# A four-block hybrid transformer on one core: seven banks for the first projections, later denominators, and row statistics on GpSimd in the rotary intervals

## What was changed

1. The first batch (j = -1) spreads its eight fills over `pm` and the six banks of `ring`, which no head uses yet. K is projected before Q. DVE splits Q (four operations on the whole row) while POOL splits K. The choice of the expert (`pick`, small operations of DVE and ACT) comes behind the start on both engines, and on SP the constants from `wo` on, `const_rows(RBF)` included, come behind the stores of the first records and the loads of the first three heads.
2. `gather` leaves more time between the steps of the denominators: 12 us to the reciprocal (4.5 before), 3 to `keep` (2), 4 to `spread` (3.5), 8 to `scale` (4.5).
3. In rotary intervals (12 to 15) POOL takes the means and deviations: it sums the two halves of each row's 128 columns into 64, those into 32, and so on to 1, scales, subtracts the mean into `xn`, squares, sums by halves again, and raises to -1/2. ACT then only scales `xn`. `squares`, where the sums go, is the third of the four tables, which rotary intervals don't use. The fills of rotary intervals stand 6 units apart instead of 9.

```diff
-APART = {MASKED: 3, RBF: 6, REL: 3, ROPE: 9}
+APART = {MASKED: 3, RBF: 6, REL: 3, ROPE: 6}
...
+def centred_by_pool(j):
+
+    return ROPE * B <= j < INTERVALS
...
     def norm(self, j, i, w, tick, steps):
 
-        for t in range(NT + 1):
-            self.at["stat" + w, j, i, t] = tick + t
-        tick = self.pool(("pool", j, "dev" + w, i), self.later(tick + NT, 1.0), 3.0)
+        if centred_by_pool(j):
+            for k, us in enumerate((2.9, 2.8, 2.2, 2.9, 1.9)):
+                tick = self.pool(("pool", j, "ln" + w, i, k), tick, us)
+        else:
+            for t in range(NT + 1):
+                self.at["stat" + w, j, i, t] = tick + t
+            tick = self.pool(("pool", j, "dev" + w, i), self.later(tick + NT, 1.0), 3.0)
...
-        at["recip", j, f] = self.later(base, 4.5)
-        at["keep", j, f] = self.later(at["recip", j, f], 2.0)
-        at["spread", j, f] = self.later(at["keep", j, f], 3.5)
+        at["recip", j, f] = self.later(base, 12.0)
+        at["keep", j, f] = self.later(at["recip", j, f], 3.0)
+        at["spread", j, f] = self.later(at["keep", j, f], 4.0)
...
-        return self.pool(("pool", j, "scale", f), self.later(at["spread", j, f], 4.5), 2.5)
+        return self.pool(("pool", j, "scale", f), self.later(at["spread", j, f], 8.0), 2.5)
...
+        def bank_of(name):
+
+            k = FILL[name] % 7
+            return pm if name[1] >= 0 or k == 0 else ring[:, k - 1]
...
             def filled(name):
 
-                if FILL[name] > 0:
+                if name[1] >= 0:
                     pe.wait_ge(s_pc, FILL[name])
+                elif name[2:] == (0, "va", 1):
+                    pe.wait_ge(s_pc, FILL["fill", -1, 0, "ta", 0] + 1)
+                elif name[3] != "ta":
+                    pe.wait_ge(s_pc, FILL["fill", -1, 0, "ta", name[4] % 2] + 1)
...
+                    if centred_by_pool(j):
+                        nc.scalar.activation(xn[:, t], xn[:, t], ACT.Identity, scale=rstd[:, 1, t:t + 1]).then_inc(ln[w]["xn"], 1)
+                        continue
...
+                    if i == 0:
+                        dve.wait_ge(s_pc, FILL["fill", j, i, "pr", 3] + 1)
+                        for e, (dst, source) in enumerate(((parts[:, 1, 0], proj[:, 1]), (work[:, 1], parts[:, 1, 0]),
+                                                           (parts[:, 1, 1], work[:, 1]), (parts[:, 1, 2], parts[:, 1, 1]))):
...
+            def sum_of(src):
+
+                n = C // 2
+                next_in_line(pool.tensor_tensor(squares[:, :, 0:n], src[:, :, 0:n], src[:, :, n:C], ALU.add))
+                while n > 1:
+                    n //= 2
+                    pool.wait_ge(s_ln, LN[0])
+                    next_in_line(pool.tensor_tensor(squares[:, :, 0:n], squares[:, :, 0:n], squares[:, :, n:2 * n], ALU.add))
+                pool.wait_ge(s_ln, LN[0])
...
+                sum_of(xb)
+                yield AT["pool", j, "ln" + w, count, 1]
+                next_in_line(pool.tensor_scalar(shift[:, 0], squares[:, :, 0], -1.0 / C, 1.0, ALU.mult, ALU.mult))
+                pool.wait_ge(s_ln, LN[0])
+                next_in_line(pool.tensor_tensor(xn[:, :, :], xb, shift[:, 0].unsqueeze(2).to_broadcast([P, NT, C]), ALU.add))
+                yield AT["pool", j, "ln" + w, count, 2]
+                pool.wait_ge(s_ln, LN[0])
+                next_in_line(pool.tensor_tensor(squares, xn[:, :, :], xn[:, :, :], ALU.mult))
+                yield AT["pool", j, "ln" + w, count, 3]
+                pool.wait_ge(s_ln, LN[0])
+                sum_of(squares)
```

More of the change, by code:

```diff
@@ L361, in pool_ops_to @@
 def pool_ops_to(i):
-    return sum(POOL_OPS[k // B] for k in range(i))
+    return sum(POOL_OPS[k // B] if k else 4 for k in range(i))
 class Steps:
@@ L725, in _ @@
             const1(bv[:, 3], rowb(a["L1_attn_b_bv"]))
+            start, finish = Steps(starts()), Steps(finishes())
+            start.go(-1)
+            sp.wait_ge(s_set, SETS)
+            for n in range(3):
+                load(n)
             for s, (w, bias) in enumerate((("L0_attn_a_Wo", "L0_attn_a_bo"), ("L0_attn_b_Wproj", "L0_attn_b_bproj"),
@@ L742, in _ @@
             const_rows(RBF)
-            start, finish = Steps(starts()), Steps(finishes())
-            start.go(-1)
-            sp.wait_ge(s_set, SETS)
-            for n in range(3):
-                load(n)
             for rd in ROUNDS.values():
@@ L1243, in statistics @@
             def statistics(name, w, count, b):
+                done = sum(not centred_by_pool(interval_of(f)) for f in range(count)) if w == "f" else count
                 for t in range(NT + 1):
@@ L1348, in finishes @@
                                           xb[:, 4 * h:4 * h + 4], ALU.add).then_inc(s_pc, 1)
[L1349 to L1351 removed]
+                    if not centred_by_pool(j):
+                        yield AT["statf", j, f, 0]
+                        dve.wait_ge(s_pc, FILL["fill", j, f, "wo", 1] + 1)
+                        yield from statistics(("statf", j, f), "f", f, b)
                     if not normalised_by_scalar(j):
@@ L1478, in deviation @@
+            def deviation(w, turn):
+                count = sum(not centred_by_pool(interval_of(f)) for f in range(turn)) if w == "f" else turn
                 pool.wait_ge(ln[w]["aggr"], NT * (count + 1))
```

129 lines of the change are left out of this document (84 added, 45 removed).

## The computation

```python
x = x + attn_a0(norm(x))   # masked softmax, keys k >= query
x = x + ffn0(norm(x))      # x @ W[idx] + b[idx], idx = argmax(logits + gumbel)
x = x + attn_b0(norm(x))   # weights exp(-sigma * |q - k|^2), no softmax
x = x + ffn0(norm(x))
x = x + attn_a1(norm(x))   # relative positions, _rel_shift, softmax
x = x + ffn1(norm(x))      # x @ weight.T + pooled @ disha
x = x + attn_b1(norm(x))   # rotary q and k, softmax
x = x + ffn1(norm(x))
```

## Baseline

| what | value |
|---|---|
| time of the runs | 2877.52, 2879.32 (median), 2900.76 us |
| the profiled execution | 2876.3 us, its span 2874.6 us |
| busy over the span | PE 93%, PEld 56%, DVE 73%, ACT 73%, POOL 29% |
| mean granted PE clock | 0.983 |
| moved by DMA | 250.62 MB, 87 GB/s in the mean |

### One profiled run, no edit

The page is one execution under the profiler, slowest core; times in us unless marked ns, Lnnn a source line. Parts: engine busy times, 40 slices in busy tenths (PEclk is TensorE's granted clock), DMA queues, the critical chain, the costliest instruction groups (busy, mean ns, idle before and its releaser), DMA issues.

```text
span 2874.6 us, 107108 instructions
## 1 busy us (share of the span) xinstructions
PE 2686.7 (93%) x43744; PEld 1607.1 (56%) x43744; DVE 2085.0 (73%) x5639; ACT 2107.1 (73%) x3765; POOL 827.9 (29%) x1493
## 2 busy tenths in 40 slices
PE   4999999999999999999999999899999999999995
PEld 2666665655556555666666666566544444444443
DVE  3888888722212238888888788788789989989993
ACT  1677776799999986666666666566677878878774
POOL 3212223322303423612622451251114131140111
PEclk9999999999999999999999999999999999999997
DMA  6333232343323442311421331231123223232221
GB/s 173 91 91 113 85 115 77 117 125 113 118 86 119 129 119 77 113 50 49 122 69 50 92 101 49 71 105 44 42 73 95 63 61 92 69 102 64 67 66 32
DMA packets 197778, 250.62 MB, mean 87 GB/s; under 512 B 48340, under 2 KB 113748, under 8 KB 197288
## 3 DMA queue, kind: packets, MB, share of 16 engines
q1 hardware_dynamic: 197288, 243.77, 28.9%
HBM read 133.28 MB, written 100.14 MB: 81 GB/s over the span
## 4 chain that ended last, share of the span: by engine, by line
PE 70%; DVE 18%; issue 5%; ACT 3%; SPq 2%; DMA 1%; POOL 1%; DVEq 0%; ACTq 0%; POOLq 0%
PE ppv L956 30%; DVE mx L1213 11%; PE ring L815 6%; PE ring L863 6%; PE ring L826 5%; PE ring L800 5%; PE ring L896 3%; PE pm L987 2%; DVE seen L1197 2%; DVE seen L1208 1%; ACT probs L1091 1%; PE ring L912 1%; PE pm L1040 1%; PE pm L972 1%; PE pm L1031 1%
## 5 line engine op out<-in xcount | busy, mean ns | idle before, releaser
L1091 ACT ACTIVATE probs<-ring 128x512 f32<-128x512 f32 (+1 forms) x3280 | 1972.6, 685 | 694.0 <-PE ring L815 320.7
L1213 DVE TENSOR_REDUCE mx<-ring 128x1 f32<-128x512 f32 (+2 forms) x2112 | 1289.7, 650 | 249.5 <-PE ring L863 90.8
L956 PE MATMUL ppv<-probs,values 128*32 128x128 f32 x30208 | 1156.4, 279 | 10.0 <-POOL probs L1467 3.0
L956 PEld LDWEIGHTS ppv<-probs,values 128*32 128x32 f32 x30208 | 798.5, 110 | 329.0 <-issue 173.1
L1208 DVE CUSTOM_DVE_ANT_0 seen<-ring,low_seen 128x512 f32<-128x512 f32 x576 | 392.6, 682 | 74.5 <-PE ring L863 74.2
L870 PE MATMUL ring<-kst,qst 48*128 48x512 bf16 (+1 forms) x1060 | 368.5, 395 | 42.8 <-DVE mx L1213 20.8
L826 PE MATMUL ring<-qst,kst 51*128 51x512 bf16 (+2 forms) x1092 | 353.6, 390 | 3.0 <-ACT probs L1091 1.7
L1437 POOL CAST mparts<-mall 128x8 bf16<-128x8 f32 x192 | 36.6, 191 | 891.8 <-DVE mall L1231 744.2
L863 PE MATMUL ring<-kst,qst 112*128 112x512 bf16 (+3 forms) x768 | 251.6, 328 | 11.8 <-DVE mx L1197 7.8
L815 PE MATMUL ring<-qst,kst 115*128 115x512 bf16 (+3 forms) x768 | 251.4, 327 | 0.0
L1467 POOL TENSOR_SCALAR_AFFINE_SELECT probs<-probs 128x512 f32<-128x512 f32 x128 | 81.3, 635 | 572.1 <-ACT probs L1091 353.6
(11 more groups left out here) (140 smaller groups left out, 2965.2 us busy)
## 6 DMA issues: line engine op xcount, KB each, us to landing
qst<-records_q SPq DMA_DIRECT2D x448, 96.0 KB
heads_out<-osb SPq DMA_DIRECT2D x256, 128.0 KB, 2.1
kst<-records_k SPq DMA_DIRECT2D x320, 96.0 KB
records_k<-parts SPq DMA_DIRECT2D x96, 256.0 KB, 3.3
records_q<-parts SPq DMA_DIRECT2D x96, 256.0 KB, 3.4
kst<-records_k SPq DMA_DIRECT2D x128, 102.0 KB
oT<-heads_out SPq DMA_DIRECT2D x64, 128.0 KB, 2.7
den<-inverses SPq DMA_DIRECT2D x48, 128.0 KB, 2.6
```

What stands on the lines that cost most here:

```text
L956: mm = pe.matmul(ppv[32 * g:32 * g + 32, c:c + P], values[:, (n // H) % 2, v:v + 32], src[:, at * P:(at + 1) * P], start=u == 0 and qt < 4 ...
L1091: nc.scalar.activation(probs_of(rd.n, u), src, ACT.Exp, scale=1.0 if rd.s == RBF else SCALE).then_inc(s_exp, 1)
L1213: ins = dve.tensor_reduce(mx[:, slot, to:to + 1], bank[:, at * P:(at + nt) * P], AX.X, ALU.max)
```

## On the chip

Faster: a run takes 1.4% less time than it did.

The changed kernel takes 2841.4 us (median of 4 runs, 2839.3 to 2843.0); the kernel before, run beside it, 2883.2 us (4 runs, 2877.5 to 2900.8). The ratio is 0.9861, with a 95% interval of 0.9825 to 0.9896. Forecast were 2846 us and a range of 2830 to 2867. The profiled execution took 2840.0 us with a span of 2838.2, against 2876.3 and 2874.6: 36.4 us less of span, where the prediction's sum was 32.0. The total is right, and partly by luck: of its three parts the start and the denominators came out near the forecast, the means gave 7.0 us more than forecast for other reasons than it names, and falls of the clock in two masked intervals took 4.1 of that back.

A forecast was written before the change was run, and what follows sets the result against it. PE was taken to bound the masked, RBF and relative stages, DVE the rotary stage until PE takes over. Terms 0 - 13.9 - 18.1 = -32.0 from 2876.3 gave 2844.3 profiled, 2846 us median; range 2830 to 2867.

The forecast's parts named there:

- the first rival: Rotary stage: PE takes over as the bound, so the means give only 3 us; 2860 us in all, chance 0.22.
- Part 1, the start: Before the first head: row maxima start 10 us earlier, but SP's issuing sums to 66.3 us against 66.16; gain 0.
- both stand behind the same SP: Start: the first scores need the maxima row's DMA and the constants, both queued on SP; gain 0.
- The third rival: Start: PE's clock rises 12 us later, up to 6 us, plus 2 for the row; 2854 us, chance 0.08.
- Part 2, the denominators: RBF and relative intervals: later reciprocal and product save 2, 4.2 and 7.7 us; -13.9, bounds -18 and -6.
- masked intervals: 0: Masked intervals: later denominators gain 0, as PE's loss there is to the maxima row behind SP's gathering.
- Part 3, the means: Rotary intervals: means and deviations on POOL, fills packed; -5.2 us per full interval, -2.5 the last; -18.1, bounds -29 and +1.
- A pair costs what the statistics row says: Rotary intervals: 16 statistics and aggregation pairs of 0.281 us leave DVE, 4.5 us an interval.
- With PE kept fed both should go: -3.5: Rotary intervals: slow clock behind two blocks of statistics, about 2.5 and 1 us, goes; -3.5 us per full interval.
- I take +2.8: Rotary fills 6 units apart instead of 9 leave PE less slack: +2.8 us an interval, bounds 0 and +6.
- the second rival: Rotary stage: fills cost nothing more, a further slow stretch goes; -8 us per full interval, 2834 us, chance 0.12.
- rival 4: Rotary intervals: POOL's chain is late, a normalisation 8 us longer, ACT and PE wait; 56 us, 2900 us, chance 0.06.

The follow-up runs named there:

- experiment 3: The kernel before with only the rotary means and deviations on GpSimd, fills 9 units apart and denominators early: 2848.2 us, ratio 0.9913.
- experiment 6: The changed kernel with the late constants dealt out in the loop, one to a unit from the first head on: 2833.2 us, ratio 0.9853.
- experiment 5: The changed kernel with its rotary fills 9 units apart again instead of 6: 2836.5 us, ratio 0.9863.
- experiment 8: The kernel before, reciprocals early, with only POOL's product behind the eight normalisations in relative intervals: one execution, interval 10 took 247.2 us, interval 11 257.0.
- experiment 7: The changed kernel with, in masked intervals, SP's gathering 5 units later and DVE's two squares 2 units apart: 2839.2 us, ratio 0.9871.
- experiment 4: The kernel before with only the rotary fills 6 units apart instead of 9: 2871.3 us, ratio 1.0005.
- experiment 2: The kernel before with the later denominators alone: 2859.1 us, ratio 0.9928.
- experiment 9: The changed kernel with GpSimd's subtraction of the mean done seven times instead of once: 2907.2 us, one execution.
- experiment 1: The kernel before with the edits of the start only (banks, order of K and Q, DVE's split, SP's order): 2879.5 us, ratio 1.0017.
- Experiment 12: The changed kernel shifted by two more memsets on DVE ahead of the first statistics: 2846.4 us.

## Review

### Why the prediction was right, and where not

**What bounds it.** It said that DVE is the bound in the rotary stage, until PE takes over. PE took over sooner: the first rival's mechanism, though not its time. Of 4.5 us off DVE's queue 2.0 came out per interval (experiment 3, without the clock's part), and the interval is then some 169 us of PE and 9 of waiting. That PE is the next bound is read from these windows; no run took work off PE.

**Part 1, the start: 0 predicted, 0.2 found.** The sum of SP's terms, 66.3 us, stands beside 66.61 measured; the maxima started at 47.3 to 48 instead of 46. The step "both stand behind the same SP" is shown by experiment 6, where 11.8 us came out as soon as the constants stood elsewhere. Missed was the landing: head 0's scores came at 71.11, not by 70. Between issue and scores lie 4.5 us here and 2.2 before and in experiment 6. It is the row that lands late, not the constants: in the trace the last step of the constants' semaphore is at 67.44 and that of the row's at 71.02 (in experiment 5 at 70.11 and 71.04, with the scores at 71.13). The third rival's clock did not come: full clock came at 79.2 us, 3 us earlier than before, not 12 later. This is why scores that start 2.7 us later end in a first eviction 0.2 us earlier, and it is luck. Two profiles with full clock at 79.2 us, experiment 3 with the old start and the changed kernel with the new, have it at 81.68 and 82.82. Over the five profiles with the old start it is at 81.7 us in the mean, over the five with the new one, unshifted and with the constants where the change puts them, at 83.1. So the start costs about 1 us, inside the bounds given.

**Part 2, the denominators: -13.9 predicted, -14.9 found** (1.9, 4.6 and 8.4; alone, 15.9). The intervals came to 245.6 and 251.6, forecast 246 and 251. That the meeting with POOL's product was more than lateness, as the prediction took from the Trainium skill (SBUF — State Buffer, "Who interferes with whom"), is shown by experiment 8: with the reciprocal as early as before, moving the product alone took two thirds of interval 10's gain. That it is the port that costs there, no run tells. Missed was the split: 5.1 of the 14.9 us are clock. The "masked intervals: 0" looked wrong in the trace after (+2.4 and +1.7) and was nearly right: 3.4 of those 4.1 us are two falls. Five profiles with the early reciprocal have 129.1 to 131.7 us for interval 2, seven with the late one (without experiment 7's mends) 129.2 to 131.5. Without the clock's part these are 128.3 to 129.1 and 129.2 to 129.8: the later denominators cost interval 2 some 0.7 us, and interval 3 nothing that shows. How a fall comes or stays away this pair shows, PE in the kernel before and then in the changed one, at the same place:

```profile
488.72 0.39 PE L906 MATMUL ring<-kst,qst 48*128 48x512 bf16 x1 [1.83 <-DVE mx L1213]
...
489.91 1.16 PE L993 MATMUL pm<-wv,xnT 128*128 128x128 f32 x8 [0.69 <-DVE values L1320]
```

```profile
491.22 0.39 PE L927 MATMUL ring<-kst,qst 48*128 48x512 bf16 x1 [1.83 <-DVE mx L1244]
...
492.41 2.08 PE L1020 MATMUL pm<-wv,xnT 128*128 128x128 f32 x8 [0.69 <-DVE values L1363]
```

The pauses are equal to a hundredth, 1.83 and 0.69 us; once the fill behind them runs at full clock (1.16 us), once at half (2.08).

**Part 3, the means: -18.1 predicted, -25.1 found.** This is the step that was mis-sized, in all three of its terms:
- "A pair costs what the statistics row says ... 4.5 us an interval": 2.0 came out (experiment 3), because PE is the next bound.
- "With PE kept fed both should go: -3.5": the clock gave 7.4 an interval in experiment 3, and 6.2 in the changed kernel (8.5, 3.4 and 6.8). I had counted one stretch of slow clock fully and another weakly; there were three in each interval, and each cost 1.7 or 3.4 us. The prediction's own first rival had "some 7 us" of slow clock an interval, and part 3 used half of it. They were to be had from short windows of the trace before: all three of an interval, with their prices, stood there.
- "I take +2.8" for the packing: 2.5 to 2.7 in experiment 4, where DVE still has the statistics, but about 1 with them gone (experiment 5). The two edits were priced apart, and taking the statistics away eased the packing. The near hit in experiment 4 is luck as well: a third of 12.5 us, from which the 2.8 is said to come, is 4.2.

With the measured terms the sum for an interval is -2.0 - 6.2 + 1 = -7.2; measured were -8.6, -5.8 and -8.1, forecast -5.2. It lands near the second rival (-8 each), whose words "fills cost nothing more, and a further slow stretch goes" were the better description. Against that the last interval's 2.5 came out as said, by another way: 5.9 less of work and waiting, and 3.4 lost to the clock, which had been at 1.00. Not all of the clock's 6.2 belongs to the means: the later reciprocals alone save some of it (experiment 2).

**POOL.** The sum by halves took 1.26 + 2.55 = 3.8 us, forecast 3.4 and 0.5 for waits. The chain "ends about one unit late": it ended 5.2 us early, since subtract and square took 1.9 each, not 2.4, and the pieces start sooner. So rival 4 was far off. Its price was of the right size (56 us for a chain 8 us longer; experiment 9 has 67 for one 11.4 longer), by another way than it named.

### What to carry to other kernels

Where the tensor engine's clock can fall, split every interval's length into what the clock took (short windows, one minus the granted clock) and the rest before explaining it. Two kernels can differ by 7 us through falls alone (experiment 1), and an edit that costs 2.7 us of slack can look like a gain (experiment 4). A chain of starts is as fast as the one queue behind it: count that queue's issues in order, and move what nobody needs yet behind the first thing that is waited for.

### What the runs showed of the hardware that was not expected

- **A fall costs whole portions.** In the 14 profiles, from interval 1 to 15 and apart from the two stretches below, each interval's loss is 1.7 us or a multiple of it (3.4, 5.1, ...), to within the rounding of the clock. Before some stands one long pause of PE (2.24 us before the fall at 325 us of the changed kernel), before others none above 0.6 us (the one at 2178 us of the kernel before). Here is the fall in interval 13 of the changed kernel (windows, columns as in the earlier trace rows):

```profile
2264.00:2268.00 4.00, 4.00 (x65) 1.81 (x62) 3.97 (x8) 3.68 (x9) 1.24 (x5) 1.00 0.42 127
2268.00:2272.00 4.00, 2.47 (x30) 1.12 (x32) 4.00 (x7) 1.99 (x4) 3.76 (x4) 0.82 0.11 37
2272.00:2276.00 4.00, 4.00 (x48) 1.50 (x44) 2.42 (x5) 1.81 (x4) 2.89 (x7) 0.50 0.09 22
2276.00:2280.00 4.00, 4.00 (x70) 1.68 (x64) 3.31 (x7) 2.90 (x6) 0.00 (x0) 0.82 0.40 131
```

PE idles 1.5 us in the second window while DVE is busy all through, and the next us run at half clock. The kernel before, with 12 falls, spreads over 1.3% (2864.5 to 2900.8 in all its runs); that the falls are what its runs differ by is likely, but only profiled runs show them.

- **In two of the 14 profiles the clock stood at half for 34 us**, in interval 7 of experiments 8 and 12, with PE busy throughout; it cost 17.1 of the clock's us and lengthened that interval by 14.1 (159.2, not 145.1). Experiment 12:

```profile
1056.00:1060.00 4.00, 3.31 (x40) 1.44 (x40) 1.33 (x3) 1.98 (x4) 0.00 (x0) 0.84 0.54 160
1060.00:1094.00 34.00, 34.00 (x224) 11.35 (x223) 17.65 (x54) 12.82 (x23) 1.07 (x6) 0.52 0.09 25
1094.00:1100.00 6.00, 6.00 (x75) 2.63 (x77) 4.68 (x18) 4.04 (x8) 0.31 (x1) 1.00 0.02 3
```

Its cause is open.

- **DVE and POOL stretch each other.** In the start of the changed kernel POOL's split of K, beside DVE's of Q, has its third and fourth steps at 1.38 and 2.98 us, where its first two took 1.04 and 2.13:

```profile
24.75 2.13 POOL L1648 TENSOR_TENSOR work<-proj,parts 128x1024 f32<-128x1024 f32 x1
26.95 1.38 POOL L1650 CAST parts<-work 128x1024 bf16<-128x1024 f32 x1
28.41 2.98 POOL L1652 TENSOR_TENSOR parts<-work,parts 128x1024 bf16<-128x1024 f32 x1
```

DVE's second cast runs meanwhile for 2.49 us, its first took 1.17. It cost the start little, since SP's queue decides there.
